# Two transformer blocks on eight cores: the 17-row tails of the contraction as 32-row fp32 matmuls at row groups of their own

## The chip, the cores and the metric

One Trainium2 chip, all 8 of its cores. Every core runs the same program on its own inputs, and nothing is exchanged between cores. The metric is the device time of one execution in microseconds (us), which is the time of the slowest core.

## The reference

The input x has 2 sequences of 512 tokens with D = 144 features, and each sequence has one conditioning row. Two blocks follow each other. Cut to what matters:

```
mod = silu(c) @ ada_w + ada_b                 # 6 rows of 144: shift, scale, gate, twice
h = layernorm(x) * (1 + scale) + shift
x = x + gate * (softmax(q k^T / 3) v @ wo + wo_b)        # 16 heads of 9 features
h = layernorm(x) * (1 + scale) + shift
block 0:  x = x + gate * (gelu(h @ fc1 + b1) @ fc2 + b2)          # 144 -> 576 -> 144
block 1:  logits = h @ w_gate; the best 2 of 4 experts, softmax over the two
          x = x + gate * sum_e cw_e * (gelu(h @ w1_e + b1_e) @ w2_e + b2_e)
```

All is fp32. D = 144 is 128 + 16, so each contraction over the features is a main part of 128 rows and a tail of 16 rows; with the bias as one more row the tail has 17.

## The kernel before

**Tiling.** Each core has one sequence as four token tiles of 128, its own tile first. It computes block 0 for all four, since block 1 needs keys and values of all tokens, and block 1's queries, attention output and experts for its own tile alone. Halves (`u`) are two tiles. The order of the work is written out by hand for each engine; semaphores join the engines, and each engine takes its instructions in the order written.

**Order of the work.** Normalise and modulate (norm 0), project to q, k, v, split q and k into six bf16 parts per head (the three split queries of later tiles and the keys of head groups 1 to 3 on GpSimd), transpose them, then the loop of attention of block 0. It has 32 steps `i` (4 token tiles times 8 head pairs). A step does `for_max` (scores of a pair of heads, 512 columns each), `row_max` on VectorE (one reduction over 1024 columns of PSUM), and per two steps (a group) `max_parts` on GpSimd, `less_queries` (two transposes, which carry the maximum into the queries) on TensorE, `less_out` on VectorE; then `less_max` (scores once more, with the maximum taken off), `exponential` on ScalarE and `group_outputs` (probabilities times values). A PSUM slot is used by a maximum and then by a score, three slots in all. Rows that belong to a finished tile (`outputs_to_tokens`, `outputs`, `tokens_to_heads`, `project_heads`, `residual`) lie between the steps. Then fc1 and fc2 for half 0 and half 1, norm 2, the projections of block 1, eight steps of attention for the own tile, and the experts (18 tiles of 128 hidden features, `up_tile`; then 20 matmuls down).

**Tails before.** For q, k and v the tail is an fp32 matmul over 128 rows, of which 17 hold something and the others are zeros (`w_tail` and `hR` are cleared first). For fc1, the router and the experts (`PART_NORMS`), the tail is one bf16 matmul over 102 = 6 x 17 rows, the six products of the parts of a number split in bf16. The modulated tail is split on VectorE (`normalise_parts`, `modulated_parts`, `tail_parts`, L601 to L624). The weights are split on GpSimd (`split_weights`, L266 and L268: two casts and two subtractions for each of 10 pieces, 288 or 289 columns by 102 rows), and these pieces stand between the `max_parts` of the loop of block 0.

**Values and gates before.** `values(t)` (v of tile t) is computed in steps 1, 2, 3 and 5 of the loop, and `gate_row(n)` (four rows) in steps 5, 8, 10 and 12. `keep_warm` issues bf16 matmuls of 512 columns whose result nobody reads.

**The last token tile.** In both blocks its last four heads go a way of their own (`last_outputs`, L731 to L737): 12 heads are transposed to tokens, divided and transposed back, and then the last four likewise.

Of the kernel before, what the change touches and what calls it, by code (L numbers as in the profile page):

```python
# [41 lines left out]
RP = NPART * KT_  # L42
PART_NORMS = (1, 3)
LESS_X0, LESS_X1 = (0, -1, 0, -1, 0, -1), (0, 0, 0, 0, 0, -1)
LESS_Y0, LESS_Y1 = (0, 0, 1, 1, 1, 0), (0, 0, 0, 0, 1, 0)
W_FC1, W_GATE = 0, HID
W_EXP = W_GATE + E
NWP = W_EXP + E * HID
PIECE = P * 9 // 4
FC1_PIECES, EXP_PIECES = 2, 8  # L50
EXP_BOUNDS = [W_GATE + (NWP - W_GATE) * n // EXP_PIECES for n in range(EXP_PIECES + 1)]
N_SPLIT = 4 * (FC1_PIECES + EXP_PIECES)
GATED_WO0, GATED_W2, GATED_WO1, GATED_B2, GATED_W2E = 2, 5, 7, 9, 18
# [13 lines left out]
QKV_BANK = ((2, 0, 6, 1), (6, 2, 4, 5))  # L67
KEYS0_BANK = (6, 7, 7, 6)
KEYS1_BANK = ((0, 3), (7, 6))
V0_BANK = 6  # L70
# [5 lines left out]
UP_AHEAD = 8  # L76
LOGIT_BANK, UP1_BANK = 0, 3
# [28 lines left out]
def two_blocks(nc, x, cond, consts, ada_cols, ada_gates, wqkv, w_tails, w_parts, wo, wo_tails, w1, w2, b2, out):  # L106
    ctx = ExitStack()
    with ctx:
# [27 lines left out]
        w_tail = sb("w_tail", [P, NWT])  # L136
        wR = sb("wR", [RP, NWP], bf16)
        w_rest = sb("w_rest", [RP, NWP])
# [10 lines left out]
        NC_ = (P, 8, 8, E, 4)  # L149
        cst = sb("cst", [P, sum(NC_)])  # L150
        idf, ln_w, ln_b, gate_m, less = [cst[:, sum(NC_[:n]):sum(NC_[:n + 1])] for n in range(5)]
# [41 lines left out]
        LN = "st ag ve y z zr zt ztr h r".split()  # L193
# [31 lines left out]
        def _(sp):  # L225
# [5 lines left out]
            sp.wait_ge(s["wt_pad"], 1)  # L231
            sp.dma_start(w_tail[0:RG, 0:3 * D], w_tails[:, 0:3 * D]).then_inc(s["wt0_in"], 16)
# [4 lines left out]
            sp.dma_start(w_tail[0:RG, 3 * D:], w_tails[:, 3 * D:]).then_inc(s["wt1_in"], 16)  # L237
            sp.dma_start(w_rest[:, 0:W_GATE], w_parts[:, 0:W_GATE]).then_inc(s["wf_in"], 16)
            sp.dma_start(wo_m[:, :, :], wo.rearrange("l p f -> p l f")).then_inc(s["wo_in"], 16)
            sp.dma_start(wo_t[:, :, :], wo_tails.rearrange("l p f -> p l f")).then_inc(s["wo_in"], 16)  # L240
            sp.dma_start(w1_m[:, 0:HID], w1[:, 0:HID]).then_inc(s["w1_in"], 16)
            sp.dma_start(w2_0[:, 0:NM0 - 1, :], w2[0:(NM0 - 1) * P, :].rearrange("(m p) d -> p m d", p=P)).then_inc(s["w2_in"], 16)
            sp.dma_start(w2_0[0:R0 + 1, NM0 - 1, :], w2[(NM0 - 1) * P:HID + 1, :]).then_inc(s["w2_in"], 16)
            sp.dma_start(w_rest[:, W_GATE:], w_parts[:, W_GATE:]).then_inc(s["wt2_in"], 16)
            sp.dma_start(w2_1[:, :, :], w2[HID + 1:, :].rearrange("(m p) d -> p m d", p=P)).then_inc(s["w2e_in"], 16)
            sp.dma_start(b2_row[:, :, :].rearrange("p e d -> p (e d)"), b2.partition_broadcast(P)).then_inc(s["w2e_in"], 16)
            sp.dma_start(w1_m[:, HID:], w1[:, HID:]).then_inc(s["we_in"], 16)

# [5 lines left out]
        def _(pool):  # L254
# [6 lines left out]

            def split_weights(lo, hi, at):

                part, rest = wR[:, lo:hi], w_rest[:, lo:hi]
                for n in range(2):
                    pool.tensor_scalar(part, rest, less[0:RP, 2 + n:3 + n], 1.0, ALU.mult, ALU.mult).then_inc(s["w_split"], 1)  # L266
                    pool.wait_ge(s["w_split"], at + 2 * n + 1)
                    pool.tensor_tensor(part if n else rest, rest, part, ALU.subtract).then_inc(s["w_split"], 1)  # L268
                    pool.wait_ge(s["w_split"], at + 2 * n + 2)

            def split_fc1(m):
                split_weights(m * PIECE, (m + 1) * PIECE, 4 * m)

# [82 lines left out]
            for m in range(5):  # L356
                split_experts(m)
                max_parts(0, 8 + m)
# [1003 lines left out]
```

## Time and profile before

| what | value |
| --- | --- |
| median of 3 runs (lowest, highest) | 160.9 us (160.64, 161.92) |
| the profiled execution | 161.49 us |
| its span, slowest core (core 7) | 159.9 us |
| spans of cores 0 to 7 | 155.9, 157.6, 154.7, 157.6, 154.9, 159.2, 155.9, 159.9 us |
| their mean granted TensorE clock | 0.967, 0.957, 0.967, 0.957, 0.967, 0.946, 0.956, 0.947 |
| busy on core 7: TensorE, VectorE, ScalarE, GpSimd | 135.6, 100.2, 78.3, 67.9 us |

Times inside the kernel are counted from the first instruction of core 7. A clock of 1.00 is 2.4 GHz, 0.50 is 1.2 GHz. PE is TensorE, DVE VectorE, ACT ScalarE, POOL GpSimd. An fp32 matmul appears as two instructions, so x16 of an fp32 line is eight matmuls.

### The profile page before, as it was taken

How to read it: one execution, taken by the hardware profiler on the slowest of the kernel's cores; microseconds unless marked ns; L12 is line 12 of the kernel's file. 1: busy time of each engine (PE TensorE's matmuls, PEld its weight loads, DVE VectorE, ACT ScalarE, POOL GpSimd, SP SyncE). 2: the span in 40 equal slices, each digit the busy share in tenths (PEclk: the TensorE clock that was granted, in tenths of full speed). 3: DMA queues.
4: the chain of work that ended last, by engine and by line, in shares of the span. 5: the costliest groups of instructions: out<-in, count | busy, mean ns of one | idle time of the engine just before them, and what ended most of it. 6: DMA issues, size and time to landing. Idle time of an engine off the chain costs nothing.

```text
span 159.9 us, 4585 instructions; the slowest of 8 cores (154.7 to 159.9 us)
## 1 busy us (share of the span) xinstructions
PE 135.6 (85%) x1562; PEld 84.8 (53%) x1562; DVE 100.2 (63%) x255; ACT 78.3 (49%) x114; POOL 67.9 (42%) x153
## 2 busy tenths in 40 slices
PE   5977968978999999798899789989773699578993
PEld 2324634754556565454566557674640256335982
DVE  0038686667766987897894628855869960145551
ACT  3041443359677685955678621182490556801420
POOL 7313146575586777777647104011001139801200
PEclk9999995599999999999999999999999557999999
DMA  4797659938500000000000000000000000000000
GB/s 43 116 246 246 147 112 233 168 115 187 227 0 4 4 0 4 6 2 4 0 4 4 0 0 0 4 4 0 0 0 4 0 0 4 0 0 2 4 0 18
DMA packets 5836, 7.65 MB, mean 48 GB/s; under 512 B 311, under 2 KB 4698, under 8 KB 5585
## 3 DMA queue, kind: packets, MB, share of 16 engines
q1 hardware_dynamic: 5671, 7.30, 18.5%
q10 hardware_dynamic: 144, 0.07, 1.1%
q8 instruction: 13, 0.21, 0.6%
q14 instruction: 8, 0.07, 0.1%
HBM read 7.29 MB, written 0.07 MB: 46 GB/s over the span
## 4 chain that ended last, share of the span: by engine, by line
PE 48%; DVE 15%; issue 11%; POOL 10%; ACT 6%; DMA 6%; DVEq 1%; POOLq 0%; ACTq 0%
PE ps L1038 9%; DMA X<-in_x 6%; PE ps L981 5%; DVE mx L652 5%; PE ps L963 5%; PE ps L1288 3%; PE ps L1258 3%; POOL wR L266 2%; ACT kT L393 2%; ACT prob L446 2%; PE ps L1174 2%; POOL wR L268 2%; POOL w_rest L268 2%; PE ps L828 2%; PE ps L870 2%
## 5 line engine op out<-in xcount | busy, mean ns | idle before, releaser
L652 DVE TENSOR_REDUCE mx<-ps 128x2 f32<-128x1024 f32 x40 | 48.4, 1221 | 10.9 <-PE ps L963 10.2
L446 ACT ACTIVATE prob<-ps 128x1024 f32<-128x1024 f32 x40 | 40.3, 1024 | 16.4 <-PE ps L981 15.4
L1038 PE MATMUL ps<-prob,vS 128*32 128x128 f32 x640 | 26.7, 289 | 0.0
L828 PE MATMUL ps<-warm 128*128 128x512 bf16 x69 | 19.9, 428 | 1.6 <-DVE warm L674 1.6
L963 PE MATMUL ps<-kT,qT 54*128 54x512 bf16 x80 | 17.2, 421 | 4.3 <-ACT prob L446 1.7
L1038 PEld LDWEIGHTS ps<-prob,vS 128*32 128x32 f32 x640 | 15.8, 113 | 8.1 <-issue 6.7
L981 PE MATMUL ps<-qmT,kT 56*128 56x128 bf16 x320 | 17.8, 231 | 1.8 <-DVE qmT L657 1.8
L259 POOL TENSOR_TENSOR rstd<-ve,minus_half 128x2 f32<-128x2 f32 (+1 forms) x7 | 4.9, 697 | 32.8 <-DVE ve L572 32.8
L283 POOL CAST qk<-mx 128x4 bf16<-128x4 f32 x20 | 4.0, 201 | 28.2 <-DVE mx L652 26.9
L981 PEld LDWEIGHTS ps<-qmT,kT 56*128 56x128 bf16 x320 | 10.3, 99 | 10.5 <-issue 10.0
L828 PEld LDWEIGHTS ps<-warm 128*128 128x128 bf16 x69 | 7.2, 108 | 9.5 <-issue 5.4
L266 POOL TENSOR_SCALAR wR<-w_rest,cst 102x288 bf16<-102x288 f32 (+1 forms) x20 | 10.2, 511 | 2.2 <-POOL w_rest L268 2.0
L399 ACT ACTIVATE hT<-ps,ab_b,ab_a 128x256 f32<-128x256 f32 (+1 forms) x7 | 3.8, 549 | 12.9 <-PE ps L836 10.3
L393 ACT ACTIVATE kT<-ps 128x1024 bf16<-128x1024 bf16 x7 | 6.9, 1039 | 6.1 <-PE ps L922 6.1
L657 DVE COPY qmT<-ps 128x256 bf16<-128x256 bf16 x20 | 5.7, 284 | 6.5 <-PE ps L1019 6.5
L563 DVE BATCH_NORM_STATS2 st<-X 128x6 f32<-128x144 f32 x13 | 3.7, 304 | 9.5 <-DMA X<-in_x 8.8
L963 PEld LDWEIGHTS ps<-kT,qT 54*128 54x128 bf16 x80 | 4.5, 97 | 8.3 <-issue 7.4
L298 POOL TENSOR_TENSOR w<-w,gates 128x288 f32<-128x288 f32 (+1 forms) x12 | 8.8, 776 | 0.0
L1019 PE MATMUL ps<-idb,qk 128*128 128x128 bf16 x40 | 5.9, 231 | 2.5 <-POOL qk L285 2.5
L268 POOL TENSOR_TENSOR wR<-w_rest,wR 102x288 bf16<-102x288 f32 (+1 forms) x10 | 7.4, 735 | 1.5
L268 POOL TENSOR_TENSOR w_rest<-w_rest,wR 102x288 f32<-102x288 f32 (+1 forms) x10 | 7.3, 733 | 1.5
L393 ACT ACTIVATE qT<-ps 128x512 bf16<-128x512 bf16 (+1 forms) x7 | 5.4, 777 | 4.8 <-PE ps L883 2.1
(149 smaller groups left out, 224.6 us busy)
## 6 DMA issues: line engine op xcount, KB each, us to landing
w<-in_w SPq DMA_DIRECT2D x1, 1296.0 KB, 17.3
w_m<-in_w SPq DMA_DIRECT2D x1, 1152.0 KB, 9.1
w_rest<-in_w_parts SPq DMA_DIRECT2D x1, 919.6 KB
ada_c<-in_ada_cols SPq DMA_DIRECT2D x2, 290.0 KB, 8.8
ada_c<-in_ada_cols SPq DMA_DIRECT2D x1, 580.0 KB, 9.7
wq_m<-in_wqkv SPq DMA_DIRECT2D x1, 432.0 KB, 8.6
X<-in_x SPq DMA_DIRECT2D x2, 144.0 KB, 9.4
ada_g<-in_ada_gates SPq DMA_DIRECT2D x1, 288.0 KB
```

Source lines behind the costliest of these rows:

```text
L266: pool.tensor_scalar(part, rest, less[0:RP, 2 + n:3 + n], 1.0, ALU.mult, ALU.mult).then_inc(s["w_split"], 1)
L268: pool.tensor_tensor(part if n else rest, rest, part, ALU.subtract).then_inc(s["w_split"], 1)
L298: pool.tensor_tensor(to, to, by, ALU.mult).then_inc(s["gated"], 1)
L393: act.activation(out_, in_, ACT.Copy).then_inc(sem_, 1)
L446: act.activation(prob[:, g % PROBS, 2 * pp:2 * pp + 2, :, :], ps[:, b:b + 2, :].rearrange("p b (c q) -> p b c q", c=T), ACT.Exp, scale=1.0 ...
L652: v.reduce_max(mx[:, j % 2, 2 * n:2 * n + 2], ps[:, b:b + 2, :], AX.X, negate=True).then_inc(q["mx"], 1)
L657: v.tensor_copy(qmT[:, g % 2, :, :].rearrange("p n s -> p (n s)"), psb[other_bank(l, 2 * g + 3)][:, 0:2 * P]).then_inc(q["qm_ev"], 1)
L828: mm(ps[:, bank, :], warm[:, 0:P], warm[:, :], start=True, stop=True)
L963: last = mm(ps[:, b + hh, :], qT[rows, j % 2, n, :], kT[rows, n, :], start=True, stop=True)
L981: last = mm(ps[:, b + hh, c * P:(c + 1) * P], kT[rows, k % NPAIR, c * P:(c + 1) * P], qmT[rows, g % 2, pp, :], start=True, stop=True)
L1019: last = pe.transpose(psb[other_bank(l, 2 * g + 3)][:, pp * P:(pp + 1) * P], qk[:, 0, j, 4 * m + 2 * pp:4 * m + 2 * pp + 2, :], idb[:, :])
L1038: last = mm(ps[RG * h:RG * (h + 1), bank, c0:c0 + P], vS[:, m, c, h, :], prob[:, g % PROBS, h, c, :], start=(c == 0), stop=(c == T - 1), t ...
```

## The change

1. **Tails.** All tails become fp32 matmuls over 32 rows. Tail weights lie at the row group (32 partitions) at which they are used: `w_tail` has two copies for the two tiles of a half, `w1_t` has the fc1 tiles at three row groups and the expert tiles at three, and the router at the fourth. The modulated tail `hR` has to stand at each of these row groups, so `transpose_z` makes it there: matmuls of 32 columns of `z` against the identity, one for each row group (3 for norm 1, 4 for norm 3, one per tile for norms 0 and 2). `tails` is then one VectorE instruction for every norm. Tails of different row groups and PSUM banks follow each other.
2. **No split.** `split_weights`, `normalise_parts`, `modulated_parts` and `tail_parts` go, with the 1.15 MB of `w_parts`. New are `w1_tails` (512 KB), and `w_tails` for both blocks in one transfer (216 KB, before 54 and 54). GpSimd gets the gating of `w2_1` and `b2_row` (11 instructions) in the loop of block 0 instead of in block 1, and in block 1 the split of half of the keys of the last two tiles.
3. **Values and gates** of block 0. `values` stands between `queries` and `keys(0)` in place of four warming matmuls, `gate_row(0)` after `keys(0)` in place of two, the other gate rows in steps 1, 3 and 8.
4. **Columns of the modulation** for norms 1, 2, 3 (four multiply-and-sum instructions and three small ones each, on VectorE) move into steps 8, 10, 12 of the loop of block 0. Before, they stood ahead of the loop, after the last residual of attention, and ahead of the loop of block 1.
5. **Last token tile in one chain.** All 16 heads are divided and transposed together, in both blocks; in block 1 `outputs_to_tokens` now stands behind the last `group_outputs`.
6. **Block 1.** Queries in two halves, one key half on VectorE, one `less_out` on ScalarE, two warming matmuls ahead of each of the first five `for_max`, one ahead of each of the next three, and 8 in place of 2 in the tail.
7. **Experts** in three groups of six tiles over three banks each, all mains of a group and then its six tails.

```
-        wR = sb("wR", [RP, NWP], bf16)
-        w_rest = sb("w_rest", [RP, NWP])
+        w_tail = sb("w_tail", [2 * RG, 2, 3 * D])
+        w1_t = sb("w1_t", [P, NWT1 + NWTE])
...
-            for m in range(FC1_PIECES):
-                split_fc1(m)
-                max_parts(0, 6 + m)
-            for m in range(5):
-                split_experts(m)
-                max_parts(0, 8 + m)
+            for n in range(5):
+                gate(w2_1[:, 2 * n:2 * n + 2, :], gates[:, 3:4, :].broadcast_to([P, 2, D]))
+                max_parts(0, 8 + n)
...
-            columns(1)
+                if i in (8, 10, 12):
+                    columns(i // 2 - 3)
+                    modulation(i // 2 - 3)
...
+                    for r in range(FULL_TAILS.get(n, 0)) if n in FULL_TAILS else (k,):
+                        c = k * P if n in FULL_TAILS else 0
+                        last = mm(ps[RG * r:RG * (r + 1), ZT_BANK[n][u], c:c + P], z[:, t, P:P + RG], idf[:, :],
+                                  start=True, stop=True, tile_position=(0, RG * r), skip_group_check=True)
...
+                    rows = slice(RG * (t % TU), RG * (t % TU + 1))
+                    mm(ps[:, QKV_BANK[l][t], k0:c1], hR[rows, u, 0:P], w_tail[rows, l, k0:c1],
+                       start=False, stop=True).then_inc(s["qkv_mm"], 1)
...
-            keep_warm(4, 4)
+            values(0)
+            values(1)
             keys(0)
-            keep_warm(4, 2)
+            gate_row(0)
...
+                    rows, c = slice(tail_at(0, m), tail_at(0, m) + RG), m % 2 * P
+                    mm(to, w1_t[rows, c:c + r], hR[rows, u, 0:SU], start=False, stop=True, skip_group_check=True).then_inc(s["fc1_mm"], 1)
...
-                    for_max(1, i, 0)
+                    for_max(1, i, 2 if i <= LAG else 1)
...
-            outputs_to_tokens(1, 0)
             group_outputs(1, NGRP[1] - 1, 0)
             group_outputs(1, NGRP[1] - 1, 1)
+            outputs_to_tokens(1, 0)
+            keep_warm(3, 1)
             last_to_tokens(1)
+            keep_warm(3, 4)
+            last_tokens_to_heads(1)
+            keep_warm(3, 3)
...
+                for m in range(2):
+                    for b in range(3):
+                        up_tile(UP_GROUPS[g] + 2 * b + m, False)
```

## Rows read from the trace of the kernel before

**Rows 1.** GpSimd's instructions in order of time, one period: start, us, line.

```profile
62.39 0.20 POOL L283 CAST qk<-mx 128x4 bf16<-128x4 f32 x1 [0.19 <-POOL wR L268]
...
65.12 0.74 POOL L268 TENSOR_TENSOR wR<-w_rest,wR 102x288 bf16<-102x288 f32 x1
66.06 0.20 POOL L283 CAST qk<-mx 128x4 bf16<-128x4 f32 x1 [0.19 <-POOL wR L268]
```

**Rows 2.** Costliest groups: xcount, busy us, mean ns, idle before and its releaser.

```profile
L657 DVE COPY qmT<-ps 128x256 bf16<-128x256 bf16 x20 | 5.7, 284 | 6.5 <-PE ps L1019 6.5
L298 POOL TENSOR_TENSOR w<-w,gates 128x288 f32<-128x288 f32 (+1 forms) x12 | 8.8, 776 | 0.0
```

**Rows 3.** VectorE in order of time: row maxima of steps 0, 8, 14 and 30.

```profile
24.40 1.21 DVE L652 TENSOR_REDUCE mx<-ps 128x2 f32<-128x1024 f32 x1
...
39.97 1.23 DVE L652 TENSOR_REDUCE mx<-ps 128x2 f32<-128x1024 f32 x1 [0.58 <-PE ps L963]
...
51.49 2.35 DVE L652 TENSOR_REDUCE mx<-ps 128x2 f32<-128x1024 f32 x2
...
79.39 2.34 DVE L652 TENSOR_REDUCE mx<-ps 128x2 f32<-128x1024 f32 x2
```

**Rows 4.** Chain that ended last, in order of time, one step.

```profile
48.81 0.57 PE ps L1038 x16
49.38 0.33 PE ps L981 x8
49.71 0.22 PE ps L963 x2
```

**Rows 5.** Busy time by stretch, core 7: us, PE, PEld, DVE, ACT, POOL, clock, DMA, GB/s.

```profile
20.00:24.00 4.00, 2.56 (x25) 1.31 (x22) 3.45 (x19) 1.68 (x5) 1.69 (x4) 1.00 0.53 112
24.00:31.00 7.00, 6.45 (x33) 4.17 (x32) 4.21 (x8) 2.64 (x4) 4.70 (x13) 0.53 1.01 210
...
119.00:124.00 5.00, 1.93 (x12) 0.63 (x12) 3.95 (x4) 1.32 (x2) 0.42 (x2) 0.95 0.02 3
124.00:133.00 9.00, 7.77 (x100) 4.16 (x98) 6.15 (x8) 4.59 (x5) 3.26 (x9) 0.50 0.00 0
135.00:142.00 7.00, 4.52 (x88) 2.84 (x82) 1.64 (x7) 3.89 (x6) 4.28 (x6) 1.00 0.00 0
```

**Rows 6.** The same view on core 1, tail of block 1's attention.

```profile
139.00:142.00 3.00, 3.00 (x9) 1.15 (x9) 1.45 (x6) 0.00 (x0) 0.55 (x1) 0.55 0.00 0
```

**Rows 7.** The chain: fc1 and fc2 of half 0.

```profile
89.50 1.06 PE ps L1154 x4
...
94.59 0.77 PE ps L1156 x5
...
98.90 0.22 PE ps L828
```

**Rows 8.** GpSimd's first split of keys, first and last instruction, in order of time.

```profile
22.03 0.43 POOL L211 CAST qk<-qk 128x288 bf16<-128x288 f32 x1 [5.12 <-DVE qk L219]
...
24.00 0.46 POOL L219 TENSOR_TENSOR qk<-sp_p,qk 128x144 bf16<-128x144 f32 x1
```

**Rows 9.** VectorE: one instruction of the columns for norm 1, in order of time.

```profile
22.04 0.58 DVE L631 SCALAR_TENSOR_TENSOR ada_c<-ada_c,silu_row 128x145 f32<-128x145 f32 x1
```

**Rows 10.** TensorE: the first maxima of block 1, in order of time.

```profile
119.55 0.89 PE L963 MATMUL ps<-kT,qT 54*128 54x512 bf16 x6 [0.85 <-ACT kT L393]
```

**Rows 11.** The chain: last token tile of block 1.

```profile
137.16 0.49 ACT oS L393
...
137.79 0.52 PE ps L1051 x3
...
142.83 0.32 DVE X L672
```

**Rows 12.** The chain: experts up, mains and tails.

```profile
146.75 1.89 PE ps L1258 x16
...
148.69 0.24 PE ps L1260 x4
```

More of the change, by code:

```diff
@@ L39 @@
 NORMS = range(4)
[L42 to L53, printed above, removed]
+FULL_TAILS = {1: 3, 3: 4}
+TAIL_ROWS = (2 * RG, 3 * RG, 2 * RG, 4 * RG)
+TAIL_COLS = (P, SU, P, P)
+W_T1, W_TE = 0, 2 * P
+NWT1 = 2 * P
+NWTE = 6 * P
+GATED_WO0, GATED_W2, GATED_B2, GATED_W2E, GATED_WO1 = 2, 5, 7, 16, 18
 LAG, SLOTS = 4, 3
@@ L260, in rstd_of @@
                                    ALU.pow).then_inc(ln[n]["y"], 1)
[L262 to L272, printed above, removed]
-            def split_experts(m):
-                split_weights(EXP_BOUNDS[m], EXP_BOUNDS[m + 1], 4 * (FC1_PIECES + m))
             def max_parts(l, n):
@@ L343, in _ @@
             gate_proj(0)
+            max_parts(0, 5)
             pool.wait_ge(s["gates_a"], 2)
@@ L375, in _ @@
                 gate(b2_row[:, 2 * m:2 * m + 2, :], gates[:, 3:4, :].broadcast_to([P, 2, D]))
-            for m in range(0, NM1, 2):
-                gate(w2_1[:, m:m + 2, :], gates[:, 3:4, :].broadcast_to([P, 2, D]))
+            max_parts(0, 7)
+            for n in range(5):
+                gate(w2_1[:, 2 * n:2 * n + 2, :], gates[:, 3:4, :].broadcast_to([P, 2, D]))
+                max_parts(0, 8 + n)
+            gate(w2_1[:, 10:12, :], gates[:, 3:4, :].broadcast_to([P, 2, D]))
+            max_parts(0, 13)
+            rstd_of(1, 0)
+            max_parts(0, 14)
+            max_parts(0, 15)
+            for n in range(6, 9):
+                gate(w2_1[:, 2 * n:2 * n + 2, :], gates[:, 3:4, :].broadcast_to([P, 2, D]))
+            gate_proj(1)
+            rstd_of(1, 1)
+            for u in range(U):
+                rstd_of(2, u)
+            pool.wait_ge(s["qk_ev"], 2 * T)
+            split(pool, a[1]["spp"], 0, 1, slice(TU, T), slice(NH // 2, NH), sp_p)
+            for n in range(NHG):
+                max_parts(1, n)
             rstd_of(3, 0)
@@ L480, in _ @@
             queries_out(0, 0, 0, NPAIR, 7, 1)
+            for t in range(T):
+                values_out(0, t)
+            gate_out(0)
             keys_out(1)
-            values_out(0, 0)
+            gate_out(1)
             keys_out(2)
-            values_out(0, 1)
-            values_out(0, 2)
+            gate_out(2)
             keys_out(3)
@@ L743, in _ @@
             variance_eps(1, 1)
-            columns(2)
             normalise(1, 1)
-            normalise_parts(1, 1)
-            modulation(2)
-            modulated_parts(1, 1)
-            tail_parts(1, 1)
+            tails(1, 1)
             for t in tiles_of(2, 0):
@@ L1164, in up_tail_features @@
                 pe.wait_ge(ln[1]["r"], u + 1)
-                for m in range(NM0):
+                for m in (0, 2, 4, 1, 3):
                     up_part(u, m, False)
@@ L1221, in _ @@
             pe.wait_ge(s["x_new"], 2 * T)
-            queries(1, 0, 0, NPAIR, 7)
+            for h in range(2):
+                queries(1, 0, 4 * h, 4 * h + 4, 7, SU * h)
             pe.wait_ge(a[1]["spv"], NSPLIT_Q + NSPLIT_K)
@@ L1299, in _lay_out, with tail @@
     L0, L1 = "L0_cond_", "L1_cond_"
-    def tail(w, under, times=NPART):
-        return np.concatenate([w[P:D], under] * times)
+    def tail(w, under, times=1):
+        return np.concatenate([filled(np.concatenate([w[P:D], under]), RG)] * times)
     def filled(w, rows=P):
```

364 lines of the change are left out of this document (147 added, 217 removed).

## The prediction, made before the changed kernel was run

> **What bounds the kernel now.** I read the chain that ended last first, then each engine in order of time, then busy time by stretch. No engine bounds the whole; the chain changes hands.
>
> - In block 0's loop, from step 15 to step 25, the chain runs over GpSimd's weight splits. One period is 66.06 - 62.39 = 3.67 us for two steps [rows 1]: 0.76 us of `max_parts` and 2.9 us of one split piece with its waits. The next `max_parts` waits for the piece, with it the transposed queries, scores and all behind. Seen there: `max_parts` starts 0.19 us after the piece's last instruction.
> - Before step 15 it passes between DVE and PE, and through split keys and queries on GpSimd. Steps 0 to 8 take 39.97 - 24.40 = 15.57 us, steps 8 to 14 take 11.52, steps 14 to 30 take 27.90 [rows 3].
> - TensorE's clock: 1.2 GHz in most of 24 to 31 us, after a stretch of four us with PE busy for 2.56; and 1.2 GHz from 124 to 133, after a stretch of five us with 1.93 busy [rows 5].
> - Between the blocks' loops and at the end the chain is mostly PE's own work [rows 7, 12].
>
> **The change, part by part.** All times on core 7; a minus is a gain.
>
> *Start to step 0: 0.* `w_tail` grows from 54 to 216 KB and lands later; at 210 GB/s [rows 5] that is 0.8 us, and PE waits for it ahead of the first projection. Against it, columns 1 no longer stand ahead of the copies of the keys on DVE (four instructions of up to 0.58 us [rows 9], then three small ones). The two tails of a half overlap instead of following each other, but ScalarE's copy of the first is the one on the path, so that gives nothing. I take 0, bounds -0.5 and +0.8. Values and gate row 0 replace six warming matmuls where PE waited for DVE: no cost as long as the split of the first keys covers them; if not, 0.5 us.
>
> *Steps 0 to 8: -3.2.* Without values and gates between them, the steps wait for GpSimd: three splits of keys, one of queries, each about 24.46 - 22.03 = 2.4 us [rows 8], with three `max_parts` of 0.5 between. Starting 0.35 us later than now, at 22.4, the chain gives keys at 24.9, 27.2, 30.2 and queries of tile 1 at 33.2 us. Then: transposes 0.5, `exponential(1)` first on ScalarE, its copy of the queries 1.0, `exponential(2)` 1.05, which frees the slot, two matmuls: step 8 starts at 36.8 instead of 39.97. Part of it is that PE's work lies in the 1.2 GHz stretch now; if the clock falls again, 1.8 of the 3.2 come back. Bounds -1.4, -4.2.
>
> *Steps 8 to 14: +2.2.* The moved columns have no idle DVE here. Per group DVE has two reductions at 2.34/2 = 1.17, one `less_out` 0.28 [rows 2] and its wait, and now four multiply-and-sums and a modulation. While GpSimd works such an instruction took 0.58 [rows 9], else about 0.3; four take 1.0 to 1.9, I take 1.45, and 0.5 for the small ones. Sum of a group 2.34 + 0.33 + 1.95 = 4.6, three groups 13.8, against 11.5 now. So DVE becomes the bound in these six steps. Lower bound 3 x 4.1 = 12.3 (+0.8), upper 3 x 5.1 = 15.3 (+3.8).
>
> The Trainium skill (GPSIMD Engine Reference, Specifications) says that GpSimd shares its SBUF interfaces with VectorE, which slows instructions of VectorE with two SBUF inputs. The trace agrees with the 0.58 us while GpSimd was busy [rows 9].
>
> *Steps 14 to 30: -1.3.* GpSimd now has a gating of 0.78 per group [rows 2] and `max_parts` of 0.76, together 1.5, far under 3.67. Next in line are DVE, 2.65 for a plain group, 3.2 with `outputs`, 4.1 with a residual, sum of the eight groups 25.1; and PE, 2 x (0.57 + 0.33 + 0.22) [rows 4] plus the transposes 0.22, 2.5, with the work of finished tiles up to 3.8. The greater of both in each group gives 26.0, friction 0.6: 26.6 against 27.9. Bounds 0 and -2.5.
>
> *End of the loop: +0.2.* `transpose_z` for norm 1 has six matmuls of 32 columns instead of two transposes; where PE runs four such side by side, eight take 0.57 [rows 4], so six take 0.43 against 0.22.
>
> *Last tile, fc1 and fc2 of half 0: -1.2.* Now 98.90 - 89.50 = 9.4 us [rows 7], with PE waiting twice, once per chain of heads. In one chain: transposes 0.34, wait for the copy of the last heads, transpose to 0.8, three mains 1.4, two transposes 0.35, two mains 0.95, tails, projection 0.88, fc2 2.65. The five tails of 256 columns are the open price: 0.77 now [rows 7]. A 128-column fp32 matmul takes 1.89/8 = 0.236 [rows 12], so 256 take 0.47: five in a row 2.35, three side by side 0.9. I take 1.05, since the only fp32 matmuls at groups of their own, the column groups of L1038, run 8 x 0.236 / 0.57 = 3.3 times as fast as alone, and pairs at row groups in bf16 (L963, two of 512 columns in 0.22) fully overlap [rows 4]. Sum 8.2.
>
> *Half 1 to the projections of block 1: -0.3.* The DVE chain of hR is 2 us shorter, but PE's mains and fc2 cover it; its tails cost 0.3 more as above. What remains is that x of tiles 0 and 1 comes earlier, so that PE no longer waits for z, and overlapping tails of the projection.
>
> *To the first maximum of block 1: -1.05.* Now the first matmul is at 119.55, after four copies of keys on ScalarE [rows 10]. In the new order the last wait is GpSimd's split of half of the late keys: 2.45 [rows 8] after the last copy of q and k at 115.2, then eight transposes 0.5 and two warming matmuls 0.43: first maxima end at 118.9 and not at about 119.9. Without GpSimd's part DVE would set it and the gain would be 1.5.
>
> *Block 1's loop: -2.5.* PE has 7.77 us of its 9 at half clock [rows 5]. At 2.4 GHz, walking the eight steps with 1.17 per reduction, 0.75 for `max_parts`, 1.05 per exponential, and the extra warming matmuls, the last exponential ends 14.6 us after the first reduction instead of 17.1. That needs the full clock. The warming matmuls put PE at about 4.5 us busy in the first six, while 1.93 in five preceded the fall [rows 5] and 4.52 in seven did not make core 7 fall.
>
> *Its last tile: -0.8.* `outputs_to_tokens` waited for ScalarE's copy (137.16 + 0.49) and held up the last `group_outputs`, which had their probabilities at about 137.2 [rows 11]. The wait goes (1.0), the single chain saves a round of about 1.3, and the eight warming matmuls give 1.5 back: from the last exponential to the residual 4.85 us, now 142.83 - 137.2 = 5.65.
>
> *Experts: +0.9.* Tails now: four in 0.24 [rows 12], 18 in 1.07. New: 18 x 0.236 = 4.25 in a row, at three groups side by side 1.42; I take 1.5. Modulation on ScalarE waits for four more matmuls at the row groups: 0.3. Changing between full and 32-row matmuls 0.15. Bounds +0.4 and +3.7.
>
> The Trainium skill (TensorEngine Tiling, Key Properties) says that a change of tiling mode drains TensorE. By it each block of tails would cost a little more, which the trace shows as 0.57 for what is 0.47 in two rounds of 0.236 [rows 4]. The same page says that row tiles need different PSUM banks, as here.
>
> **The sum.** 0 - 3.2 + 2.2 - 1.3 + 0.2 - 1.2 - 0.3 - 1.05 - 2.5 - 0.8 + 0.9 = -7.05. The span goes from 159.9 to 152.9, the profiled time from 161.49 to 154.4. The median shown is 0.6 under the profiled run: 160.9 - 7.05 = **153.9 us**. Slowest stays a core with late inputs: core 7 has 5 us over core 2, of which the early slow clock is some 2.
>
> **The rivals.**
> 1. *The clock falls again in block 1's loop.* For it: the four us before the first maximum have as much waiting as now, and the four warming matmuls between the key transposes are gone; core 1 fell in the tail of attention [rows 6], where core 7 with 4.52 of 7 us busy did not [rows 5], so it hangs on little. Then the loop gains nothing (+2.5) and warming matmuls at double length cost 0.4: 156.8.
> 2. *Tails do not overlap.* fc1 2 x (2.35 - 1.05) = 2.6, experts 4.25 - 1.5 = 2.75: 153.9 + 5.35 = 159.3. Against it: 0.57 for eight [rows 4]. For it: no row shows fp32 at row groups, and each matmul is two instructions at one row group. The Trainium skill (TensorE: Matmul & The Clock Gate, What overlaps and what doesn't) has matmuls start and end strictly in order; with two instructions each, only neighbours' halves would overlap, a factor 2. As a mechanism here: experts 18 x 0.236 / 2 = 2.1 (+0.6), fc1 +0.2: 154.7. The eight in 0.57 speak against it.
> 3. *Slower than before: PE starves in steps 8 to 13.* DVE sets 2.3 us per step there, PE has 1.25 to 1.4, busy 0.6, near the 2.56 of 4 after which the clock fell [rows 5]. A slow stretch as long as the seven or nine us of rows 5 that reaches past step 14 turns 1.6 us a step into 2.5: up to +5.0; with rival 1, 153.9 + 5.0 + 2.9 = 161.8. It decides if the fall comes after step 11; before that DVE's own work covers it.
> 4. *The loop gains all it can*: steps 0 to 8 at -4.2, 8 to 14 at +0.8, 14 to 30 at -2.0: 150.8.
>
> **How the numbers follow.** Forecast 0.45; rival 1 0.27; rival 2 0.10 (its half-way form within the forecast); rival 3 in full 0.05; rival 4 0.13. The range reaches from rival 4 to just under rival 2: 150.8 to 159.0. What a measurement of this kernel tells from no change is 1%, 1.6 us. Faster (under 159.3): forecast, 1, 4 and a half of 2, 0.88; within 1%: the other half and part of 3, 0.07; slower 0.05.
>
> **What would show it.** Right: maxima of steps 8 to 13 spaced by DVE with no idle, GpSimd idle before each `max_parts`; step 8 12.6 us after step 0; clock 1.00 from 20 to 31 us and in block 1; eighteen expert tails in about 1.5 us; five fc1 tails in about 1.05; 14.6 us from first maximum to last exponential in block 1. Wrong: a clock of 0.50 anywhere in loop 0; tails at 0.236 per 128 columns; step 14 later than 51.5; the first maximum of block 1 waiting for GpSimd beyond its 2.45 us.

## The result, and the profile of the changed kernel

| | before | changed |
| --- | --- | --- |
| median of 4 runs each (lowest, highest) | 161.24 us (160.64, 161.92) | 167.81 us (164.81, 169.64) |
| the profiled execution | 161.49 us | 165.97 us |
| its span, slowest core | 159.9 us (core 7) | 164.4 us (core 3) |

The changed kernel is slower: ratio 1.0256, 95% interval 1.0157 to 1.0355. The ratio goes by its fast executions alone (165.97 and 164.81 us), while the median is that of all four, two of which took 169.64 us. The forecast was 153.9 us, its range ended at 159.0, and slower had a chance of 0.05.

Three cores of the changed kernel, span and mean granted clock (the other five lie between 160.4 and 163.9 us):

```profile
core 0: 159.9 us, clock 0.968
...
core 3: 164.4 us, clock 0.969
...
core 7: 163.4 us, clock 0.969
```

The mean clock is hardly other than before, but all cores are longer, and the slow stretches have moved. Core 7, row maxima of steps 0, 8, 14 and 30 (they answer to [rows 3]), and two of the four multiply-and-sums that now follow the maximum of step 8:

```profile
26.91 1.23 DVE L607 TENSOR_REDUCE mx<-ps 128x2 f32<-128x1024 f32 x1 [0.32 <-PE ps L909]
...
39.41 1.22 DVE L607 TENSOR_REDUCE mx<-ps 128x2 f32<-128x1024 f32 x1 [0.57 <-PE ps L909]
40.55 0.30 DVE L586 SCALAR_TENSOR_TENSOR ada_c<-ada_c,silu_row 128x145 f32<-128x145 f32 x1
...
40.77 0.55 DVE L586 SCALAR_TENSOR_TENSOR ada_c<-ada_c,silu_row 128x145 f32<-128x145 f32 x1
...
53.24 2.35 DVE L607 TENSOR_REDUCE mx<-ps 128x2 f32<-128x1024 f32 x2
...
81.32 2.35 DVE L607 TENSOR_REDUCE mx<-ps 128x2 f32<-128x1024 f32 x2
```

Steps 0 to 8 take 12.5 us (before 15.6), 8 to 14 take 13.8 (11.5), 14 to 30 take 28.1 (27.9), and step 0 comes 2.5 us later. GpSimd, which set the period of the loop before [rows 1], now waits for the maxima (core 3, idle before `max_parts` in brackets; its other work is the gating):

```profile
63.01 0.20 POOL L272 CAST qk<-mx 128x4 bf16<-128x4 f32 x1 [1.67 <-DVE mx L607]
...
63.51 0.79 POOL L287 TENSOR_TENSOR w<-w,gates 128x288 f32<-128x288 f32 x1
67.45 0.20 POOL L272 CAST qk<-mx 128x4 bf16<-128x4 f32 x1 [3.14 <-DVE mx L607]
```

The clock of core 7 in and behind the steps with the columns. The columns of this view are those of [rows 5]:

```profile
41.00:45.00 4.00, 2.59 (x54) 1.43 (x48) 3.79 (x12) 2.41 (x3) 1.63 (x6) 1.00 0.00 0
45.00:49.00 4.00, 4.00 (x55) 2.05 (x54) 3.48 (x15) 2.30 (x4) 1.08 (x4) 0.57 0.02 4
51.00:55.00 4.00, 2.44 (x54) 1.39 (x52) 3.79 (x11) 2.54 (x3) 1.59 (x4) 1.00 0.00 0
55.00:59.00 4.00, 4.00 (x46) 2.18 (x46) 2.58 (x5) 1.57 (x3) 1.46 (x4) 0.57 0.02 4
```

DVE is busy 3.79 of 4 us, PE 2.59 and 2.44, and each time the clock falls behind that. In the kernel before, PE was busy 3.76 of 4 us there, and the clock stood at 1.00:

```profile
41.00:45.00 4.00, 3.76 (x73) 2.33 (x66) 2.84 (x4) 2.33 (x4) 2.46 (x7) 1.00 0.30 124
```

These falls come at step 10 and at step 14 or 15, in or just behind the steps with the columns. Four cores (2, 4, 5 and 6) first fall in steps 1 to 6, ahead of the columns, as core 2 of the changed kernel, whose step 8 starts at 35.7 us:

```profile
29.00:33.00 4.00, 2.55 (x47) 1.67 (x44) 2.71 (x4) 2.98 (x4) 3.06 (x9) 1.00 0.83 238
33.00:41.00 8.00, 7.99 (x93) 4.21 (x86) 6.16 (x17) 4.46 (x6) 3.96 (x10) 0.57 0.02 6
```

The slowest core falls elsewhere (core 3, same view):

```profile
8.00:12.00 4.00, 2.08 (x10) 0.76 (x8) 1.21 (x8) 1.81 (x3) 0.49 (x1) 1.00 0.98 251
12.00:20.00 8.00, 6.84 (x21) 3.17 (x21) 3.52 (x21) 1.13 (x3) 1.87 (x8) 0.57 0.76 213
...
107.00:112.00 5.00, 4.21 (x17) 3.18 (x18) 0.00 (x0) 2.83 (x5) 0.00 (x0) 0.66 0.01 2
...
124.00:133.00 9.00, 7.25 (x60) 2.64 (x57) 7.70 (x9) 3.50 (x5) 1.25 (x6) 1.00 0.00 0
```

The last row answers to 0.50 in [rows 5]: in block 1 no core is below full clock now. But seven of the eight cores fall somewhere between 25 and 59 us (before, three did, between 21 and 32), three at 12 to 20, and cores 0, 2, 3 and 4 between 94 and 120.

Last, the chain of core 3: transposes of norm 1 and the five tails (for [rows 7]), the first maximum of block 1, its last exponential and residual (for [rows 11]), then mains and tails of the experts (for [rows 12]). Start, us, what:

```profile
86.83 0.26 PE ps L779
87.09 0.35 PE ps L782 x6
...
94.68 1.83 PE ps L1093 x10
...
125.29 0.82 DVE mx L607
...
139.30 1.03 ACT prob L433
...
145.66 0.32 DVE X L626
...
152.07 1.53 PE ps L1187 x12
153.61 0.65 PE ps L1190 x12
```

### The profile page after: what moved, and what is told of

Its sections match the earlier page's. It is cut to its first block, busy times and chain, and to the rows that moved or that the text cites. A ratio compares the mean times of both kernels' runs of the same rounds, so it can differ in the third digit from the quotient of the medians.

```text
span 164.4 us, 4596 instructions; the slowest of 8 cores (159.9 to 164.4 us)
## 1 busy us (share of the span) xinstructions
PE 140.8 (86%) x1635; PEld 83.7 (51%) x1635; DVE 92.6 (56%) x232; ACT 77.4 (47%) x114; POOL 44.0 (27%) x116
## 4 chain that ended last, share of the span: by engine, by line
PE 59%; DVE 11%; issue 11%; DMA 6%; ACT 6%; POOL 5%; DVEq 0%; SPq 0%; POOLq 0%; ACTq 0%
PE ps L983 10%; DMA ada_c<-in_ada_cols 6%; PE ps L927 6%; PE ps L909 4%; DVE mx L607 4%; ACT prob L433 4%; PE ps L771 4%; PE ps L1110 3%; PE ps L1221 3%; PE ps L782 3%; PE ps L1090 3%; PE ps L1187 3%; PE ps L1093 2%; PE ps L779 2%; PE ps L793 2%
## 5 line engine op out<-in xcount | busy, mean ns | idle before, releaser
L983 PE MATMUL ps<-prob,vS 128*32 128x128 f32 x640 | 25.5, 278 | 0.7 <-ACT prob L433 0.7
L771 PE MATMUL ps<-warm 128*128 128x512 bf16 x78 | 22.7, 420 | 1.7 <-DVE warm L628 1.6
L927 PE MATMUL ps<-qmT,kT 56*128 56x128 bf16 x320 | 16.5, 218 | 3.1 <-DVE qmT L612 2.4
L909 PE MATMUL ps<-kT,qT 54*128 54x512 bf16 x80 | 15.8, 382 | 3.3 <-ACT prob L433 3.2
L927 PEld LDWEIGHTS ps<-qmT,kT 56*128 56x128 bf16 x320 | 9.7, 94 | 10.4 <-issue 9.9
L578 DVE TENSOR_SCALAR hR<-ps,ab_a,ab_b 64x128 f32<-64x128 f32 (+2 forms) x7 | 3.1, 442 | 17.0 <-PE ps L782 17.0
L382 ACT ACTIVATE hT<-ps,ab_b,ab_a 128x256 f32<-128x256 f32 (+1 forms) x7 | 3.8, 548 | 17.1 <-PE ps L782 17.1
L376 ACT ACTIVATE kT<-ps 128x1024 bf16<-128x1024 bf16 x6 | 6.2, 1030 | 4.2 <-PE ps L862 3.8
L376 ACT ACTIVATE qk<-ps 128x288 f32<-128x288 f32 (+1 forms) x8 | 2.5, 363 | 11.2 <-PE ps L799 11.2
L779 PE MATMUL ps<-cst,z 128*128 128x128 f32 x13 | 4.5, 348 | 3.7 <-DVE z L570 3.7
L217 POOL CAST qk<-qk 128x288 bf16<-128x288 f32 (+1 forms) x7 | 3.6, 512 | 14.1 <-DVE qk L225 8.7
```

What stands on the lines that cost most here:

```text
L376: act.activation(out_, in_, ACT.Copy).then_inc(sem_, 1)
L771: mm(ps[:, bank, :], warm[:, 0:P], warm[:, :], start=True, stop=True)
L779: last = pe.transpose(ps[:, Z_BANK[n][u], k * P:(k + 1) * P], z[:, t, 0:P], idf[:, :])
L909: last = mm(ps[:, b + hh, :], qT[rows, j % 2, n, :], kT[rows, n, :], start=True, stop=True)
L927: last = mm(ps[:, b + hh, c * P:(c + 1) * P], kT[rows, k % NPAIR, c * P:(c + 1) * P], qmT[rows, g % 2, pp, :], start=True, stop=True)
L983: last = mm(ps[RG * h:RG * (h + 1), bank, c0:c0 + P], vS[:, m, c, h, :], prob[:, g % PROBS, h, c, :], start=(c == 0), stop=(c == T - 1), t ...
```

## Which part of the time is where

Slow clock falls on different cores in each execution, so I read the stages on cores without it: for the changed kernel core 4 of its repetition (first run below), at full clock until its end, span 157.6 us; for the kernel before core 2 (span 154.7 us), at full clock until block 1. Both have early inputs: first statistics of x at 6.6 us. "Forecast" is the term of the sum.

| stage | before, core 2 | changed, core 4 | difference | forecast |
| --- | --- | --- | --- | --- |
| first statistics of x to step 0 | 14.7 | 16.1 | +1.4 | 0 |
| steps 0 to 8 | 13.7 | 12.5 | -1.2 | -3.2, of it 1.8 clock |
| steps 8 to 14 | 11.5 | 13.7 | +2.2 | +2.2 |
| step 14 to the modulated half 0 of norm 1 | 36.6 | 35.7 | -0.9 | -1.1 |
| to that of half 1 (last tile, fc1, fc2) | 12.0 | 12.0 | +0.1 | -1.2 |
| to both halves of norm 2 | 11.8 | 14.0 | +2.2 | -0.3 |
| to the first maximum of block 1 | 8.2 | 7.8 | -0.4 | -1.05 |
| to its last exponential | 16.9 | 15.1 | -1.8 | -2.5 |
| to the last residual of attention | 5.6 | 5.3 | -0.2 | -0.8 |
| to the last sum of the experts | 14.7 | 16.4 | +1.7 | +0.9 |
| sum | | | +2.9 | -7.05 |

Even at full clock the changed kernel is 2.9 us longer, against a core that has slow clock in its block 1; against one at full clock from start to end (154.1 us, in the run of the kernel before with warming matmuls below) it is 3.5 us longer. The rest is the inputs and the clock. Late inputs cost 2.3 to 3.1 us; two cores at full clock of the run with warming matmuls in the loop, below:

```profile
core 1: 161.6 us, clock 1.000
...
core 4: 158.5 us, clock 1.000
```

That run's late cores without a fall have 160.8 to 161.6 us, of which 0.9 is for its warming matmuls. So an estimate for the slowest core of the changed kernel without any fall is 160.7 us, 0.8 above that of the kernel before, and the falls make it 164.4 and, in the repetition, 166.9 us.

The mean clock hides this, since a core of the kernel before has no less slow clock in all (11 to 17 us, against 7 to 14 in the first profile of the changed kernel). What it costs depends on the place. Behind step 14 one fall of 3.4 us makes steps 14 to 30 28.1 us long in place of 26.6. In block 1's loop of the kernel before, 6.8 to 10.2 us of slow clock cost 0.8 to 1.8 us (first maximum to last exponential 16.2 to 17.3 us, and 15.5 at full clock in the run with warming matmuls).

## The experiments

Theory A, as it came out of the two traces: two causes add up. The changed kernel does not win what it should at full clock, since the 32-column transposes and the tails cost more than was taken; and it starves TensorE in steps 8 to 13, so the clock falls in block 0's loop, at random on some core, and the slowest core counts. The rivals were that the columns alone explain it, that the tails do not overlap at all, and that the clock of block 1 has nothing to do with the warming matmuls.

**The changed kernel once more**, to see how the slow clock wanders.

> The changed kernel again, on the chip that runs the other three, so that they have a reference: about 1.03 to 1.05 of the kernel before. It also tells whether the clock of 0.50 that all eight cores show somewhere between 31 and 58 us, and three of them between 12 and 19 us, comes back in another execution (theory: a habit of the kernel) or was that one execution's (theory: chance).

168.49 us (168.35 to 169.46) against 161.01, ratio 1.0522 (1.0428 to 1.0615). Two cores of its profiled run:

```profile
core 4: 157.6 us, clock 1.000
...
core 6: 166.9 us, clock 0.928
```

Six of eight cores fell between 28 and 59 us (three of them first in steps 1 to 6), core 6 for longest, and two at 13 to 18 (one of them also in the loop). One program on one chip spans 9 us between its cores. So the time is set by the worst core of eight, and a comparison of one core with one core would mislead.

**The columns back at their three old places.**

```
+            columns(1); modulation(1)      # ahead of the copies of the keys
...
-                if i in (8, 10, 12):
-                    columns(i // 2 - 3)
-                    modulation(i // 2 - 3)
```

> The changed kernel with the columns of the modulation back at their three old places. Theory A: the DVE work in steps 8 to 13 starves TensorE, which then also loses its clock. Then steps 8 to 14 take 13.8 - 5.8 + some friction, 9.5 to 10.5 us, no core shows 0.50 between 31 and 58 us, the columns cost 0.5 to 1.5 at their old places, and the whole is 3 to 5 us faster than the changed kernel. Theory B: the columns only fill DVE time that would be spent waiting; then steps 8 to 14 stay above 12.5 and the whole changes by under 1 us.

167.58 us (166.47 to 168.35), no gain that can be told. At full clock steps 8 to 14 take 9.8 us (13.7 with the columns) and steps 0 to 8 as long as before (12.4 for 12.5): 3.9 us less. The stage did what Theory A says, the clock only in part. No core falls any more at step 10, 14 or 15, so those falls came from the columns. But three of eight still fall in steps 1 to 6, and the slowest core (165.3 us) is one of them, core 3 at step 1:

```profile
24.00:27.00 3.00, 2.23 (x21) 1.35 (x18) 2.76 (x9) 1.23 (x6) 2.58 (x7) 1.00 0.86 214
27.00:49.00 22.00, 21.05 (x192) 11.58 (x196) 13.32 (x14) 11.21 (x15) 11.51 (x32) 0.53 0.29 85
```

What starves PE there was not tried by itself; the values and gate rows, which lay in steps 1 to 5 before, are the nearest candidate. The clock also fell later; core 4, where the loop is at full clock:

```profile
25.00:60.00 35.00, 30.71 (x528) 18.27 (x529) 28.90 (x37) 25.16 (x31) 19.84 (x53) 1.00 0.17 50
92.00:127.00 35.00, 29.93 (x173) 16.54 (x173) 19.76 (x58) 12.29 (x24) 4.70 (x11) 0.85 0.01 2
```

All eight cores were slow somewhere in 92 to 127 us, where the columns for norms 2 and 3 stand again on DVE; in the changed kernel four were. On six of them the first maximum of block 1 comes 10.3 to 10.5 us behind norm 2, where it took 7.8. That these columns are what starves PE there was not tried by itself. So the columns alone do not explain the result.

**Both transposes of a half first, then all its 32-column matmuls**, so that PE changes from full to 32-column matmuls once in a half, and not twice with a change back between.

```
                 for k, t in enumerate(ts):
                     last = pe.transpose(...)
+                for k, t in enumerate(ts):
                     for r in range(FULL_TAILS...):
```

> The changed kernel with all transposes of the main parts of a half ahead of the 32-column matmuls of its tails, so that TensorE changes once between them instead of three times. Theory A (going from full matmuls to tiled ones and back costs 0.15 to 0.2 us each time, beside the matmuls themselves): a half's group of four falls from about 1.2 us to 0.85, and over the six halves the whole gains 1.5 to 2 us. Theory B (the 32-column matmuls are slow by themselves): nothing changes beyond 0.3 us.

165.77 us (163.72 to 168.15, 6 runs), ratio 1.0252 (1.0095 to 1.0409), which lies under the repetition's 1.0522, but not under the first measurement's 1.0256. The chain of its core 6, half 1 of norm 1:

```profile
99.60 0.22 PE ps L779 x2
99.82 0.57 PE ps L783 x12
```

In the changed kernel the same half is 0.11 + 0.35 + 0.26 + 0.35 = 1.07 us, here 0.79. At full clock the stages to the two modulated halves of norm 1 and to those of norm 2 shrink by 0.3, 0.3 and 0.8 us, 1.4 in all. The start differs by too much from core to core (15.0 to 16.8 us on the four cores with early inputs, 16.0 to 17.1 in the changed kernel) to tell its share. The kernel before needed 0.30 + 0.11 + 0.15 + 0.11 us for a half of norm 2. So changing the size of the tile has a price of its own.

**Tails in one pass.** The operands are read as bf16, the upper half of each fp32 number, so a matmul is one instruction and not two. This leaves out the lower bits of the tails of fc1 and the experts.

```
-   mm(to, w1_t[rows, c:c + r], hR[rows, u, 0:SU], ...)
+   mm(to, w1_hi[rows, c:c + r], hR_hi[rows, u, 0:SU], ...)
```

> The changed kernel with the tails of fc1 and of the experts on the upper 16 bits of the same numbers, so in bf16: one pass instead of four, at the same row groups and in the same order (the lower bits of the tails are left out of the computation; the router keeps fp32). Theory A (the passes cost, with only neighbours overlapping): five fc1 tails fall from 1.83 to 0.5 us or less, 18 expert tails from 1.95 to 0.6 to 0.9, the whole gains 3 to 4 us. Theory B (changing the tiling costs): five fc1 tails stay above 1.0 and the whole gains under 1.5 us.

163.65 us (161.91 to 165.27), ratio 1.0107 (0.9968 to 1.0247), not told apart from the kernel before; its core 7:

```profile
97.17 0.67 PE ps L1095 x5
```

0.67 in place of 1.83 us for the five tails, and the three stages that hold tails shrink by 1.16, 1.16 and 1.19 us. That is the whole excess of the tails over a bf16 matmul, 3.5 us. It is an upper bound for what cheaper tails are worth, not a version to use.

**All five fc1 tails at row group 0.**

```
-    return RG * (m // 2 if l == 0 else m % 6 // 2)
+    return RG * (0 if l == 0 else m % 6 // 2)
```

> The changed kernel with the five fc1 tails all at row group 0 (its weights laid out so; the same numbers). Theory A (neighbours overlap only because their row groups differ): five tails take 10 instructions of 0.21 to 0.23 us, 2.15 to 2.35, instead of 1.83. Theory B (row groups never overlap in fp32 of 256 columns): 1.83 as before.

```profile
96.40 2.68 PE ps L1093 x10
```

Two runs, 170.59 and 174.7 us; the line is from the chain of core 2 in the first. Ten instructions take 0.268 us each. The ten mains of 256 columns and 128 rows took 2.54 us in the changed kernel, 0.254 each: at one group the tails do not overlap, and their 32 rows save nothing. Three groups give 2.68 / 1.83 = 1.46. The rival that tails do not overlap at all is out, and so is the factor 3.3 of the forecast.

**The fc1 tile of 64 features last.**

```
-                for m in (0, 2, 4, 1, 3):
+                for m in (0, 2, 1, 3, 4):
```

> The changed kernel with the 64-column tile of fc1 last among the five tails instead of third. Theory A (a tile of another width between two of 128 costs a change of tiling, twice): five tails fall from 1.83 to 1.5 or less, near the 6 half matmuls of 0.213 that in-order overlap gives, 1.3. Theory B (the width does not matter): 1.7 to 1.85.

```profile
98.29 1.63 PE ps L1093 x10
```

1.63 in place of 1.83 us, and 0.2 and 0.7 us off the two stages. The order of widths costs a little too. The total, 167.11 us from one run, says nothing.

**One warming matmul ahead of each maximum of steps 0 to 13.**

```
-                    for_max(0, i, 0)
+                    for_max(0, i, 1 if i < 14 else 0)
```

> The changed kernel with one warming matmul (512 columns, 0.22 us at full clock) ahead of each for_max of steps 0 to 13 of block 0's loop. Theory A (TensorE waits so much there, 9.4 of 12.5 us busy in steps 0 to 8 and 11.2 of 13.8 in steps 8 to 14, that its clock is taken down): cores with a clock of 0.50 between 25 and 58 us fall from 6 or 8 of 8 to none or one; steps 8 to 14 stay at 13.8, since VectorE sets them; the whole gains 2 to 4 us on the slowest core. Theory B (the falls there have another cause): as many cores fall, and the whole is the same or 1 us slower.

164.81 us (164.06 to 165.53), ratio 1.027 (1.0171 to 1.0369). No core is slow between 12 and 100 us. The same two stretches of its core 7 as above:

```profile
41.00:45.00 4.00, 3.38 (x62) 1.69 (x56) 3.79 (x15) 2.51 (x3) 1.08 (x5) 1.00 0.02 4
45.00:49.00 4.00, 3.54 (x71) 1.88 (x71) 3.79 (x13) 2.98 (x4) 2.02 (x3) 1.00 0.00 0
```

DVE has 3.79 of 4 us as before, so it is the same bound; PE has 3.38 in place of 2.59, and the clock stays. The falls in steps 1 to 6 are gone too. The fastest core is 0.9 us longer for it (158.5), the slowest 3 us shorter than in the repetition of the changed kernel (163.9 for 166.9), but only 0.5 shorter than in its first profile, whose ratio was 1.0256. So it is shown that TensorE's waiting in these steps brings the falls; what they cost the median is not well told. What is left over the kernel before, 4 us, is what the table says, plus falls of cores 0, 5 and 7 at 103 to 121 us.

**No warming matmuls in block 1's loop** (`for_max(1, i, 0)`).

> The changed kernel without the 13 warming matmuls of block 1's loop. Theory A (they keep the clock): most cores have 0.50 for 7 to 10 us between 115 and 135 us, and from the first maximum to the last exponential of block 1 takes 2 us more than the 15.1 to 16.2 it takes now. Theory B (the new order alone keeps the clock): no core falls and the loop is 0.3 to 1 us shorter.

170.6 us, one run. All eight cores fall between 120 and 142 us; core 4:

```profile
119.00:124.00 5.00, 2.38 (x24) 1.41 (x24) 3.39 (x5) 3.24 (x6) 1.47 (x4) 1.00 0.02 5
124.00:133.00 9.00, 7.05 (x78) 3.49 (x78) 7.75 (x9) 4.35 (x5) 1.66 (x8) 0.57 0.00 0
```

First maximum to last exponential takes 15.8 to 16.9 us where it took 15.1, and the first maximum comes 0.5 us earlier. The warming matmuls do what the forecast gave them.

**The kernel before, with these warming matmuls alone.**

> The kernel before with one part of the change alone: two warming matmuls ahead of each of the first five maxima of block 1 and one ahead of the next three. Theory A (the clock of block 1 hangs on the warming matmuls alone, and its gain was hidden by what the rest of the change lost): the 7 to 10 us of slow clock at 117 to 134 vanish, first maximum to last exponential takes 14.6 to 15.5 us in place of 16.2 to 17.3, and the median falls by 1 to 2.5 us. Theory B (the clock was kept by the denser order of the changed block 1, half the keys on GpSimd and one less_out on ScalarE): the slow stretch stays on most cores, and the median is the same within 1 us or up to 1 us higher.

162.45 us (161.12 to 162.83), ratio 1.0112 (1.004 to 1.0184): no gain, and by its interval about 1% longer. Cores 0 and 4 in 120 to 142 us:

```profile
120.00:142.00 22.00, 18.75 (x231) 9.61 (x229) 8.89 (x21) 9.95 (x11) 10.07 (x18) 0.77 0.01 1
...
120.00:142.00 22.00, 17.33 (x246) 10.11 (x248) 10.62 (x26) 10.41 (x12) 10.09 (x18) 1.00 0.01 2
```

Five cores keep the clock, three fall. Where it stays, first maximum to last exponential is 15.5 in place of 16.9 us, but the first maximum comes 0.5 us later (8.7 us behind norm 2 in place of 8.2), and a core that falls pays for the added matmuls as well (17.3 to 18.5 us). Core 4 has full clock from start to end:

```profile
core 4: 154.1 us, clock 1.000
```

Neither theory as stated: the warming matmuls are needed, yet alone they do not suffice, and the rest of block 1's new order has a part in it. Which part was not tried.

**A mended kernel**: the changed one with one warming matmul in steps 0 to 13, transposes first, the small tile last, only norm 1's columns in the loop, and six warming matmuls back in two waits of PE. The columns for norm 2 stand where they stood in the kernel before; those for norm 3 stand behind the last `less_out` of block 1, and not ahead of its loop as before. What that place gives was not tried by itself.

```
-                if i in (8, 10, 12):
-                    columns(i // 2 - 3)
+                if i == 8:
+                    columns(1)
...
+            keep_warm(1, 2)       # ahead of down(TU)
...
+            keep_warm(1, 4)       # between the key transposes of block 1
```

> The changed kernel with five edits: one warming matmul ahead of each maximum of steps 0 to 13 of block 0; the transposes of a half ahead of its first mains; the fc1 tile of 64 features last; the columns for norm 1 alone in step 8, those for norms 2 and 3 where they stood in the kernel before; four warming matmuls back between the key transposes of block 1. Theory A (the time above the forecast is slow clock in block 0's loop plus the measured prices of 32-column transposes, width changes and columns): no core below full clock between 12 and 60 us; at full clock the single edits add up, -2.1 (transposes), -0.9 (small tile), -2 (columns), so the median lands at 157 to 160 us, under the kernel before. Theory B (the single gains overlap or go into new waits, as with the columns alone): 162 us or more, with a slow clock of 6.8 us on most cores at 92 to 127.

162.97 us (160.79 to 164.47), ratio 1.0166 (1.0062 to 1.0271). The fastest core has 154.4 us at full clock, 3.2 less than the changed kernel. The single edits give 1.4 (transposes), 0.9 (small tile) and 1.8 (columns, steps 8 to 14 in 11.8 us), less 0.9 for the warming matmuls in the loop: they add up. No core falls between 20 and 60 us, as Theory A has it, but three with late inputs fall at 12 to 18 us and two at 107 to 118, and so the total is Theory B's.

**The same with 35 warming matmuls at the start in place of 30.**

> The same with 35 warming matmuls in place of 30 at the start. If the slow clock of 3.4 to 6.8 us at 12 to 20 us on cores with late inputs decides the slowest core, it goes, and the median falls by another 1 to 2 us; if not, cores with early inputs get 1 us longer and the median is the same or up to 1 us higher.

161.45 us (158.85 to 163.12) against 160.63: no difference that can be told. No core falls at 12 to 20 any more, and the three cores with late inputs that never fall in their work have 157.0 to 157.1 us; three still fall at 108 to 118, one at 34 to 38. Core 4, the wait ahead of that:

```profile
110.00:111.00 1.00, 0.18 (x5) 0.05 (x1) 0.79 (x4) 0.56 (x1) 0.00 (x0) 0.97 0.00 0
111.00:112.00 1.00, 1.00 (x2) 0.79 (x3) 0.90 (x3) 0.00 (x0) 0.00 (x0) 0.50 0.00 0
```

It ends at 159.9 us, core 3, like it in all but this fall, at 157.1: one fall costs 2.8 us. On the three cores that fall there the first maximum of block 1 comes 10.5 us behind norm 2, on the others 7.8.

**Four more warming matmuls in that wait**, around the transposes of norm 2's second half.

```
-            keep_warm(3, 2)
+            keep_warm(3, 3)
             transpose_z(2, 1)
+            keep_warm(0, 3)
```

> The mended kernel with the longer start, and with four more warming matmuls in the 2.5 us in which TensorE waits twice for VectorE ahead of the projections of block 1 (one ahead of the transposes of the second half of norm 2, three behind them). Theory A (the last slow clock in it, 6.8 us on three of eight cores at 108 to 118, falls out of that wait and costs the slowest core 2.6 us): no core below full clock between 100 and 120 us, all cores with late inputs within 1 us of 157.2, median 158.5 to 159.5, 1% or more under the kernel before. Theory B (the fall is not tied to that wait, and moves on as it did with the columns moved back): some cores still show 6.8 us of slow clock somewhere, and the median stays at 161 to 162.

159.26 us (158.35 to 161.07, 6 runs) against 160.9 (11 runs), ratio 0.9867 (0.9801 to 0.9932): 1.3% under the kernel before, a small gain, but clear of its interval. Three cores (the other five lie between 154.8 and 156.7 us):

```profile
core 0: 157.4 us, clock 1.000
...
core 5: 154.5 us, clock 1.000
...
core 7: 158.1 us, clock 0.988
```

No core is below full clock between 20 and 150 us; core 7 still falls at 14 to 18 us, in spite of the longer start. The fastest core (154.5) is where that of the kernel before was (154.7), and no better than that kernel's core at full clock with warming matmuls (154.1); the slowest is 1.8 us shorter. So the gain is that no core falls far behind the others; no run shows a gain from the new tails.

## Why the prediction was wrong

Two steps failed. On the slowest core the forecast span was 152.9 us and the measured ones 164.4 and 166.9. By the estimate above (160.7 us without a fall), about 8 us of this miss are there at full clock, in the terms for tails, transposes and start, and 4 to 6 us are falls of the clock. Against the kernel before (159.9 us) it is the other way round: most of the loss is falls.

*It priced slow clock on one core, and the time is that of the worst of eight.* I took the clock of loop 0 as a gain of 1.8 us on core 7, and gave its fall in steps 8 to 13 a chance of 0.05, as rival 3, with the condition that PE is busy 0.6 of the time there. PE was busy 2.59 of 4 us, the condition held, and moving the columns away, or one warming matmul a step, removed the falls at steps 10 to 15. But the falls in steps 1 to 6, on four and three of eight cores, stay with the columns moved away, and only the warming matmuls removed them: no rival had them, and the prediction allowed for them only as 1.8 us given back. Two things I had in the rows and did not weigh: the fall at 24 us came behind 2.56 of 4 [rows 5], and I forecast 0.6; and eight cores draw each time, so that a fall that is only likely on each of them is almost certain on one. The rival's price, up to 5 us, was for one long stretch; in its place came mostly short ones, and further ones at 12 to 20 and 94 to 120 us that no rival had.

*Tails: 1.05 us for five, measured 1.83; 1.5 for eighteen, measured 1.95.* The factor 3.3 came from column groups [rows 4] and bf16 pairs, and the choice was to trust them over the statement that one fp32 matmul is two instructions at one row group. Measured: 1.46 for the 256-column tails, and 18 x 0.236 / 1.95 = 2.2 for the expert tails against full-height matmuls. Rival 2's half-way form (factor 2, 2.1 us for the experts) was the better guess; for fc1 it too was short, 1.25 against 1.83. The Trainium skill (TensorE: Matmul & The Clock Gate, Measured speedup vs the span model) gives a speedup of 3.07 for four row tiles of 512 columns. The trace of fp32 tiles of 256 columns at three groups shows 1.46.

*Transposes: +0.2 and +0.3 taken in two places, needed in all.* Half a norm costs 1.07 us on PE and not some 0.5. The forecast counted the 32-column matmuls of norm 1 at the end of the loop alone, and missed those of half 1, of norm 2 and of the start. With the tails they make the +2.2 where -0.3 stood, the +0.1 where -1.2 stood, and about 0.9 of the +1.4 at the start. There, on the two cores of the table, the transposes of the two halves take 1.14 and 1.19 us of PE's time in place of 0.44 each, and the two pairs of tails 0.69 in place of 0.97 each.

*Start: 0 taken, +1.4.* The transposes were not in the term. The larger `w_tail` is felt as well: on cores 0, 2, 4 and 6 of the changed kernel the first projection waits for it (0.31 to 0.79 us idle), on no core of the kernel before; this is within the 0.8 allowed for it, and on the core of the table there is no such wait.

*Block 1: -0.4, -1.8 and -0.2 for -1.05, -2.5 and -0.8.* Signs right, each about 0.6 short. The clock was kept as said, by the warming matmuls (without them all eight cores fell). GpSimd's split ahead of the first maximum took 2.75 us in place of 2.45 (120.71 to 123.46 on core 3). Why the last tile gains so little was not tried.

*What held.* Steps 0 to 8 on core 7 (-3.1 for -3.2; 12.5 us is what it takes at full clock), steps 8 to 14 (+2.3 for +2.2) with DVE as their bound, steps 14 to 30 at 26.6 us at full clock for the 26.6 forecast, GpSimd off the chain. So the mechanism that the change was read for, splits off GpSimd, is there and worth about 1.4 us in steps 14 to 30; the terms around it outweigh it. Two small slips of the prediction change nothing: its chances for faster add up to 0.90 and not 0.88, and its steps 0 to 8 to 12.4 us and not 12.6.

*The sum of the misses* at full clock: start 1.4, steps 0 to 8 2.0 (1.8 of it clock that core 2 never lost), to the modulated half 0 0.2, the last tile with fc1 1.3, half 1 2.5, then 0.65, 0.7, 0.6 and 0.8: 10.15, and 2.9 + 7.05 is 9.95, the rest is rounding.

## What to carry to other kernels

Where a program runs on many cores and its time is that of the slowest, go through every stretch in which TensorE waits, on each core with its own input times, and price a fall of the clock there at what the slowest core would pay: here one fall cost 2.8 us, as much as the change cost at full clock. Work that is put into VectorE's busy steps may need warming matmuls beside it from the start, and a fall ahead of that work needs a look of its own: here three of eight cores still fell there when the work had been moved away. And before a price of overlap is taken from other tiles (columns, bf16), run that tile alone: the size, the number of passes and the order of widths each changed it here.

## What the runs showed of the hardware

- fp32 tails of 32 rows and 256 columns: 0.268 us an instruction at one row group; 1.46 times as fast at three groups, 1.64 times with the narrow tile last. A 32-row tile alone saves nothing over 128 rows (0.254 an instruction).
- The same ten instructions as five one-pass bf16 matmuls: 0.67 us for 1.83.
- A 128-column transpose that follows a 32-column one costs 0.26 us and not 0.11.
- The clock fell behind four us with 2.59 of them busy, and did not behind four with 3.38, VectorE's work being the same; but on another core it fell behind five us with 4.50 busy:

```profile
20.00:25.00 5.00, 4.50 (x38) 3.08 (x36) 3.19 (x7) 2.64 (x7) 3.47 (x10) 1.00 1.09 216
25.00:33.00 8.00, 7.19 (x50) 4.08 (x48) 5.84 (x7) 3.61 (x7) 5.09 (x14) 0.57 0.85 209
```

This is core 6 of the changed kernel. And core 4 of its repetition kept the clock behind four us with 2.58 busy:

```profile
27.00:31.00 4.00, 2.58 (x34) 1.42 (x33) 3.60 (x5) 2.00 (x4) 3.09 (x9) 1.00 0.97 289
```

So the busy time of a stretch does not tell by itself whether the clock falls.
